# A loop over images with three images in its body, and two steps moved by a slot or two

## What was changed

The loop body of every engine holds three images instead of one, and the one image that is left over (31 = 1 + 3 x 10) is written out ahead of the loop. The output projection of the chunk before (`step_out`) goes from slot 18 to slot 20 of TensorE, which puts it behind `step_y` in slot 19. The gating of the second half of the chunk before (`y_gate(b, c - 1, 1)`) goes from slot 9 to slot 8 of VectorE; in slot 8 it stands behind the weighting of the shared quad and ahead of scan 9. The same edit of the loop is made on all five engines.

```diff
+PER_TURN = 3
@@
-PE_XH, PE_Z, PE_DBL, PE_DT, PE_OUT = (1, 2), (3, 5), 7, 10, 18
+PE_XH, PE_Z, PE_DBL, PE_DT, PE_OUT = (1, 2), (3, 5), 7, 10, 20
@@
-DVE_NORM, DVE_Y1, DVE_DT, DVE_Y0, DVE_GATE = 0, 9, 16, 24, 23
+DVE_NORM, DVE_Y1, DVE_DT, DVE_Y0, DVE_GATE = 0, 8, 16, 24, 23
@@
             chunk(0, 0, CH + 3)
-            with dve.Fori(0, B - 1, 1) as b:
+            for b in range((B - 1) % PER_TURN):
                 for c in range(1, CH + 1):
                     chunk(b, c, CH + 3)
+            with dve.Fori(0, (B - 1) // PER_TURN, 1) as turn:
+                for k in range(PER_TURN):
+                    for c in range(1, CH + 1):
+                        chunk(turn * PER_TURN + (B - 1) % PER_TURN + k, c, CH + 3)
             for c in range(1, CH):
                 chunk(B - 1, c, CH)
```

More of the change, by code:

```diff
@@ L324, in _ @@
             chunk(0, 0, CH + 3)
-            with sp_e.Fori(0, B - 1, 1) as b:
+            for b in range((B - 1) % PER_TURN):
                 for c in range(1, CH + 1):
                     chunk(b, c, CH + 3)
+            with sp_e.Fori(0, (B - 1) // PER_TURN, 1) as turn:
+                for k in range(PER_TURN):
+                    for c in range(1, CH + 1):
+                        chunk(turn * PER_TURN + (B - 1) % PER_TURN + k, c, CH + 3)
             for c in range(1, CH):
@@ L523, in _ @@
             chunk(0, 0, CH + 3)
-            with pe.Fori(0, B - 1, 1) as b:
+            for b in range((B - 1) % PER_TURN):
                 for c in range(1, CH + 1):
                     chunk(b, c, CH + 3)
+            with pe.Fori(0, (B - 1) // PER_TURN, 1) as turn:
+                for k in range(PER_TURN):
+                    for c in range(1, CH + 1):
+                        chunk(turn * PER_TURN + (B - 1) % PER_TURN + k, c, CH + 3)
             for c in range(1, CH):
@@ L814, in _ @@
             chunk(0, 0, CH + 3)
-            with act.Fori(0, B - 1, 1) as b:
+            for b in range((B - 1) % PER_TURN):
                 for c in range(1, CH + 1):
                     chunk(b, c, CH + 3)
+            with act.Fori(0, (B - 1) // PER_TURN, 1) as turn:
+                for k in range(PER_TURN):
+                    for c in range(1, CH + 1):
+                        chunk(turn * PER_TURN + (B - 1) % PER_TURN + k, c, CH + 3)
             for c in range(1, CH):
@@ L1060, in _ @@
             chunk(0, 0, CH + 3)
-            with pool.Fori(0, B - 1, 1) as b:
+            for b in range((B - 1) % PER_TURN):
                 for c in range(1, CH + 1):
                     chunk(b, c, CH + 3)
+            with pool.Fori(0, (B - 1) // PER_TURN, 1) as turn:
+                for k in range(PER_TURN):
+                    for c in range(1, CH + 1):
+                        chunk(turn * PER_TURN + (B - 1) % PER_TURN + k, c, CH + 3)
             for c in range(1, CH):
```

## What the kernel has to compute

```
layer 0: pooled -> small attention net -> a 3x3 depthwise kernel per image
         y = depthwise(x * ch_att);  g = gelu(b1 y) * (b2 y)
         x = x + layernorm_over_channels(g)
layer 1: tokens of an image in order (4096 of them), inner width 256
         xh, z = split(x @ W_in);  xh = silu(causal_conv2(xh))
         dt, B, C = from xh @ W_x;  dt = softplus(dt @ W_dt + b_dt)
         h = exp(dt * A) * h + dt * B * xh      # 16 states per inner channel
         y = sum_n(C * h) + D * xh
         out = x + silu(groupnorm((y * silu(z)) @ W_out))
```

## The kernel as it stood

| what | value |
|---|---|
| median of 3 runs | 14091.14 us (14086.54 to 14091.33) |
| profiled execution: time, span | 14087.19 us, 14085.4 us |
| VectorE (DVE) busy | 13484.2 us, 96% |
| GpSimd (POOL) busy | 13256.8 us, 94% |
| ScalarE (ACT) busy | 12153.5 us, 86% |
| TensorE (PE) busy | 10270.4 us, 73% |
| one image | about 437 us |
| GpSimd, states times C (L1047) | 2048 of 4534 ns |
| VectorE, scan (L933) | 8192 of 1207 ns |
| output projection (L427) | 935.2 us in 1024 matmuls |

### Profiler output for the unedited kernel

How to read it: one execution, slowest core, us unless ns; L and a number is a source line. 1 busy time by engine, 2 the same in 40 slices (tenths; PEclk the granted TensorE clock), 3 DMA queues, 4 the chain that set the end, 5 groups by cost and what they waited for, 6 DMA issues and landing times.

```text
span 14085.4 us, 171990 instructions
## 1 busy us (share of the span) xinstructions
PE 10270.4 (73%) x34752; PEld 2928.6 (21%) x34752; DVE 13484.2 (96%) x12084; ACT 12153.5 (86%) x24809; POOL 13256.8 (94%) x3076
## 2 busy tenths in 40 slices
PE   6777777777777777777777777777777777777776
PEld 1222222222222222222222222222222222222221
DVE  7999999999999999999999999999999999999999
ACT  7888888888888888888888888888888888888888
POOL 6999999999999999999999999999999999999999
PEclk8788888888888888788888888888888888888887
DMA  6666666666666666666666666666666666666665
GB/s 145 158 150 158 153 163 152 154 154 157 158 154 158 151 160 154 158 155 154 155 157 161 150 160 149 160 156 155 157 151 160 155 157 153 156 154 160 154 152 126
DMA packets 1195314, 2177.48 MB, mean 155 GB/s; under 512 B 152321, under 2 KB 161594, under 8 KB 1194042
## 3 DMA queue, kind: packets, MB, share of 16 engines
q1 hardware_dynamic: 1192762, 2164.07, 65.6%
q10 hardware_dynamic: 1280, 0.02, 0.0%
HBM read 1811.17 MB, written 352.32 MB: 154 GB/s over the span
## 4 chain that ended last, share of the span: by engine, by line
POOL 51%; issue 33%; DVE 5%; ACT 4%; PE 3%; DMA 2%; SPq 1%; POOLq 0%; ACTq 0%; DVEq 0%
POOL hq L1047 36%; POOL dbx L1037 15%; DVE hq L933 3%; ACT ps_a L631 1%; DMA dt_d<-dt 1%; DMA b_rep<-bc_d 1%; DVE dbx L916 1%; PE pp L427 1%; DMA dtx_d<-sp 1%; ACT L756 0%; PE pp L395 0%; DVE pp L892 0%; ACT dbx L645 0%; PE pp L396 0%; PE ps_acc L451 0%
## 5 line engine op out<-in xcount | busy, mean ns | idle before, releaser
L1047 POOL TENSOR_TENSOR hq<-hq,c_rep 128x2048 f32<-128x2048 f32 x2048 | 9254.6, 4534 | 718.5 <-ACT carry L650 717.5
L933 DVE TENSOR_TENSOR_SCAN hq<-ps_a,dbx 128x512 f32<-128x512 f32 x8192 | 9457.3, 1207 | 364.2 <-ACT dbx L645 219.7
L631 ACT ACTIVATE ps_a<-dt_rep,A_neg 128x512 f32<-128x512 f32 x8192 | 5625.3, 687 | 1396.3 <-DVE hq L933 1323.1
L1037 POOL TENSOR_TENSOR dbx<-dtx_rep,b_rep 128x2048 f32<-128x2048 f32 (+1 forms) x1024 | 4076.8, 3981 | 88.9 <-DMA dtx_rep<-dtx_d 88.9
L645 ACT ACTIVATE dbx<-ps_a,dbx,carry 128x1 f32<-128x1 f32 x7168 | 2501.0, 349 | 169.0 <-POOL dbx L1037 64.1
L916 DVE TENSOR_TENSOR dbx<-dtx_rep,ps_b 128x2048 f32<-128x2048 f32 (+1 forms) x1280 | 2625.7, 2051 | 8.2 <-PE ps_b L439 8.2
L451 PE MATMUL ps_acc<-hq,dsum 128*32 128x512 f32 x16384 | 2352.1, 648 | 112.3 <-POOL hq L1047 111.4
L427 PE MATMUL pp<-y,w_Wout 128*128 128x512 f32 x1024 | 935.2, 1068 | 1389.2 <-ACT dt L671 1388.4
L439 PE MATMUL ps_b<-dbl,bsel 41*128 41x512 f32 x2560 | 1555.3, 690 | 356.6 <-issue 199.3
L395 PE MATMUL pp<-x,W_taps 128*128 128x512 f32 x768 | 725.3, 1046 | 870.0 <-DVE x L887 579.2
L448 PE MATMUL ps_acc<-xh,D_diag 128*128 128x512 f32 x1024 | 634.4, 704 | 177.1 <-DVE y L903 176.0
(11 more groups left out here) (123 smaller groups left out, 10109.1 us busy)
## 6 DMA issues: line engine op xcount, KB each, us to landing
dtx_rep<-dtx_d SPq DMA_DIRECT2D x2048, 256.0 KB, 5.3
dt_rep<-dt_d SPq DMA_DIRECT2D x2048, 256.0 KB, 5.8
c_rep<-bc_d SPq DMA_DIRECT2D x1024, 256.0 KB, 4.7
xr<-in_x SPq DMA_DIRECT2D x704, 256.0 KB, 10.6
b_rep<-bc_d SPq DMA_DIRECT2D x2048, 64.0 KB, 5.6
dtx_d<-sp SPq DMA_DIRECT2D x256, 512.0 KB, 2.8
dt_d<-dt SPq DMA_DIRECT2D x256, 512.0 KB, 6.0
xin<-in_x SPq DMA_DIRECT2D x256, 256.0 KB, 9.6
```

Source lines behind the costliest of these rows:

```text
L631: A(ps_a[:, BANK[i], :], dt_rep[:, q // NQ, g, :], ACT.Exp, scale=A_neg[:, q // NQ, q % NQ, g:g + 1]).then_inc(exp_done, 1)
L933: v.tensor_tensor_scan(hq[:, q % HQ, g, :], ps_a[:, BANK[i], :], dbx[:, slot(q), g, :], 0.0, ALU.mult, ALU.add).then_inc(scan_done, 1)
L1037: g.tensor_tensor(dbx[:, slot(q), m:, :], dtx_rep[:, d, m:, :], b_rep[:, q % NQ // 2, :].unsqueeze(1).to_broadcast([P, DG - m, T]), ALU.mu ...
L1047: g.tensor_tensor(quad, quad, c_rep[:, c % 2, q % NQ, :].unsqueeze(1).to_broadcast([P, DG, T]), ALU.mult).then_inc(cmul_done, 1)
```

## Expected

The prediction took VectorE (96% busy) and GpSimd (94%) to bind together. It summed 14091 - 55 (seams) - 100 (the two moves) to about 13935 us, range 13860 to 14045.

## On the chip

The edit saved 1.8% of the run time.

The changed kernel takes 13840.72 us (median of 4 runs, 13837.79 to 13843.41), against 14089.81 us before in the same comparison: a ratio of 0.9823, interval 0.9806 to 0.984. That is 249 us less.

A forecast was written before the change was run, and what follows sets the result against it.

The forecast's parts named there:

- The loop: At the turns of the hardware loop: 21 seams fewer at 2.6 us each, moving the end by about 55 us.
- VectorE's gain from the two moves: On VectorE over 256 chunks: gate filling idle time, projection behind the gelu's products, together some 150 us.
- the term of 100 us for the two moves: In the end time: of some 340 us of GpSimd's waits inside the images, 100 us taken as gained.
- the discount for GpSimd: On GpSimd: it passes on only what it waits, so 100 us is taken against VectorE's some 150 us.
- The feared stall: VectorE, behind the last quad's summing: late GpSimd stalls the gate 0.5 us in 256 chunks, about 14165 us; slower: 0.05.

## Looking back

### Why the prediction was right in direction and short in size

**The main cause.** About half of the 249 us comes from TensorE's order. The output projection stood ahead of the two products that feed the gelu, though ScalarE reads its result only 6.5 us after its end in the stretch shown. ScalarE waits for the two products, its next decays and carries come late, VectorE's scans with them, and GpSimd behind the scans. With the projection alone moved behind the products the kernel took 13960.15 us against 14086.89 us, 127 us less; VectorE's waits for the carry just behind the gelu went from 88.9 us to none, and GpSimd's waits for carries fell by 126 us. With half of it ahead and half behind 117 us came off; with twice as much ahead the kernel took 484 us more. Three images in the loop's body alone took 62 us off, and the move of VectorE's gate alone 31 us. The last 23 us or so came only with both moves together, which is near the width of the intervals.

**The loop: right, within 7 us.** The prediction read 2.6 us per seam (the turn of the hardware loop) from one scan that started late, and 55 us for 21 seams. The loop alone brought 62 us (14024.7 against 14086.89 us), 3.0 us a seam. The trace shows the seam as idle time without a releaser: VectorE stands 4.49 us and ScalarE 2.91 us at a remaining seam, and VectorE only 0.93 us, for a carry, where the seam is gone. The Trainium skill, "Runtime: NRT & Kernel Launch", section "Instruction fetch mechanics", says that instructions are prefetched in sequence and that a taken branch whose target lies outside what is held stalls until the target is fetched. The trace agrees as far as these 4.49 and 2.91 us go; that they are a fetch, no run here shows.

**VectorE's gain from the two moves: near in sum by luck, wrong in its parts.** The prediction put VectorE's gain at some 150 us. With both moves and the old loop its waits for carries fell by 176 us. But the gate (`y_gate` of the second half, one slot earlier on VectorE) was to bring 0.5 us in each of 256 chunks, 128 us, which left some 22 us for the projection. The idle time that the gate could fill was 103.8 us, in 224 chunks, and it was filled as read; yet the gate alone brought 31 us of time (14055.57 against 14086.89 us), as VectorE waited elsewhere instead, and its idle time in all fell by 40 us. Part of that stands at the gelu, where ScalarE's wait grew from 151.2 to 200.9 us; the rest was not traced. With the projection already moved the gate brought 54 us (13960.15 to 13905.97 us). The larger part was the projection, which the prediction named second and gave only those 22 us: it brought 127 us alone.

**The step that failed: the term of 100 us for the two moves, and above all what GpSimd passes on.** The prediction held that of 150 us won on VectorE only 100 us would reach the end, because GpSimd passes on only what it waits and only some 340 us of its waits lie inside the images. No row gave the 100. The two moves without the loop took 173 us off GpSimd's waits and 181 us off the time, against 176 us on VectorE: nothing was lost on the way. GpSimd's waits are caused by just those late carries. Away from where one image gives way to the next in the loop (the last quad ahead of that place and the three behind it) they were 302 us before and 144 us with the two moves, 158 of the 173 us. So of the 81 us that were missing 26 are VectorE's larger gain, and the other 55 are the discount for GpSimd, which did not show. With 181 us in place of 100 us the sum is 14091 - 55 - 181 = 13855 us, 5 us under the forecast range and 14 us above the measured time. The rest is the loop's 7 us and what separates the parts from the whole.

**The feared stall: did not come.** The way to a slower end was that the gate, one slot earlier, would find its sum unfinished and stall VectorE 0.5 us in each of 256 chunks, 128 us. VectorE's waits for that sum rose only from 10.2 to 29.3 us in all, in 48 places.

### What to carry to other kernels

Where two engines are both over 90% busy and the second waits on the first, look at what causes its remaining waits before discounting a gain: here 302 us of short waits inside the images gave back 158 us. In an engine that works in order, list what stands ahead of each result that another engine is waiting for, and move work with a late consumer behind it; that engine may be 73% busy, as TensorE is here, and still be the cause. Filling 104 us of idle time in one slot gave 31 us by itself and 54 us behind the other move, so moves are to be measured alone and together. A seam of a hardware loop cost 3 us here, on a body of some 437 us, and three images in the body in place of one won 62 us.

### What the runs showed of the hardware

The order on TensorE also decides which matmuls run at the low clock behind its wait. These are stretches of one chunk before the change: the wait, most of the projection, and the products behind it (start and end, length in us, busy us of PE, PEld, DVE, ACT and POOL, then PEclk, which is the granted TensorE clock, DMA share, GB/s):

```profile
4161.30:4166.60 5.30, 0.00 (x0) 0.01 (x1) 5.26 (x5) 3.61 (x8) 5.30 (x2) 0.88 0.26 100
4166.70:4170.10 3.40, 3.40 (x4) 1.40 (x5) 3.40 (x4) 3.37 (x10) 3.40 (x2) 0.50 0.64 163
4170.20:4172.90 2.70, 2.70 (x5) 0.95 (x3) 2.70 (x3) 1.65 (x2) 2.70 (x1) 0.65 1.04 241
```

And after: the wait, the two products, the projection:

```profile
4088.10:4094.30 6.20, 0.01 (x2) 0.00 (x0) 6.17 (x6) 4.65 (x11) 6.20 (x2) 0.72 0.22 85
4094.40:4096.20 1.80, 1.80 (x2) 0.83 (x3) 1.80 (x3) 1.77 (x6) 1.80 (x2) 0.50 0.97 240
4096.30:4097.80 1.50, 1.50 (x3) 0.64 (x2) 1.50 (x1) 1.48 (x3) 1.50 (x1) 0.54 1.07 219
4097.90:4099.60 1.70, 1.70 (x5) 0.50 (x3) 1.70 (x3) 1.67 (x3) 1.70 (x1) 1.00 1.03 206
```

In both, TensorE has done next to nothing for 5 to 6 us, and whichever matmuls come first run at a granted clock of 0.50, the lower of its two levels (1.2 GHz); after the change it is 1.00 (2.4 GHz) later in the same run of work. Before the change the projection ran at the low clock and the products partly at the high one (0.65 in the mean here); over all chunks the projection's matmuls took 1068 ns in the mean and the products' 776 and 621 ns. After it the products are the slow ones (1141 and 1035 ns) and the projection is fast (740 ns). The products are slower than before and still ready sooner, because the projection's 3.75 us are gone from in front of them. The Trainium skill, "TensorE: Matmul & The Clock Gate", section "Part 1: The HAM clock gate", has the same two levels, with the lower one after idling; the trace agrees, 0.50 and 1.00. With the projection computed twice ahead of the products the other side shows: behind this longer run of work the products took 597 and 595 ns, and 100 of the 639 us of added projection came back.
